# Adjacency product of a graph layer in two-part fp32r: each piece's low pass is put behind the high passes of the next piece

## The chip, the cores and the metric

One Trainium2 chip, all eight cores of it. The time is device time in microseconds of the slowest core; a kernel's figure is the median of its runs. The profile is of one execution, and its page shows that execution's slowest core, here core 6.

## What is computed

```python
h = jnp.maximum(_layernorm(x, axis=-1), 0.0)
h_items = item_feat @ W_item.T + b_item          # 10000 x 128
b = h @ W_user.T + b_user                        # 10000 x 128
out = x + jax.nn.relu(adj @ h_items + b)         # adj 10000 x 10000
```

All tensors are float32. Nearly all of the work and of the traffic is `adj @ h_items`.

## The kernel before

Each core takes 1250 of the 10000 users (rows of the adjacency), so it reads 1250 x 10000 floats, some 50 MB. The adjacency comes transposed: a tile is 128 items (partitions) by 1250 users (columns). There are 78 whole tiles and a tail of 16 items. Three PSUM tiles, `sums[0]` to `sums[2]`, of 512, 512 and 226 user columns, accumulate over all tiles.

A unit of work is a *piece*. Pieces 0 to 71 are one whole tile each. The last six tiles are cut by bank: pieces 72 to 74 hold two tiles each of bank 0's columns, 75 to 77 two tiles each of bank 1's, and 78, 79, 80 hold three, two and one tiles of bank 2's. So bank 0 is finished first, then bank 1, then bank 2.

Precision comes from splitting in two. ScalarE (ACT) writes the high part of a piece into `high_ring` (L316), VectorE (DVE) subtracts it from the raw piece and writes the low part into `low_ring` (L374). The same is done with h_items (`h_high`, `h_low`, in groups of six tiles). TensorE (PE) then makes three passes over a piece, each of three matmuls for a whole tile (512, 512 and 226 columns), all of them issued by line L448:

- the first high pass, `high_ring` with the weights `h_high`, which waits for ACT,
- the second high pass, `high_ring` with `h_low`,
- the low pass, `low_ring` with `h_high`, which waits for DVE.

Below, H56, h56 and L56 stand for these three passes of piece 56. In a trace row the first two differ in their last name, and the low pass names `low_ring`.

Every engine's order is written out by hand as a loop over pieces. PE has other work among the pieces: every six tiles twelve matmuls (six products, two records each) that make the next group of h_items (`multiply_items`, L441), the transposes of the normalised users ahead of pieces 8, 10 and 12 (L478), the user product ahead of piece 18 (L517) and the tail product ahead of piece 24 (L512). ACT copies each round of those transposes out (L340) right after it has split piece 8, 10 or 12, and until then splits nothing more. SP issues all DMAs; a piece's load waits only for the slot in `a_ring` (12 units), which the low part's subtraction on DVE frees. `low_done`, `high_done` and `piece_used` count pieces; `piece_used` is raised by the last matmul of a low pass, and ACT's ring has 8 units, DVE's 6:

```python
if pieces_before(i, HIGH_UNITS):
    act.wait_ge(piece_used, pieces_before(i, HIGH_UNITS))
...
if pieces_before(i, LOW_UNITS):
    dve.wait_ge(piece_used, pieces_before(i, LOW_UNITS))
```

`finish_bank` (L383) on DVE waits until all passes of a bank are counted, applies the relu and adds x, and SP stores the bank (L301). For bank 0 it stands in DVE's order behind the subtraction of piece 75, for banks 1 and 2 behind that of the last piece. Before the change PE already leaves the low passes of the last three pieces (78 to 80) to its very end.

Of the kernel before, what the change touches and what calls it, by code (L numbers as in the profile page):

```python
# [28 lines left out]
BANKS = len(WIDTHS)  # L29
# [10 lines left out]
LAST_PIECE = []  # L40
# [110 lines left out]
def product_cols(piece, tile, b):  # L151

    at = (tile - piece.tiles[0]) * piece_width(piece) + BANK_AT[b] - BANK_AT[piece.banks[0]]
    return at, at + WIDTHS[b]
# [13 lines left out]
def build(nc, adj_blocks, adj_tail, x_rows, item_groups, first_cols, later_cols, out):  # L168
    ctx = ExitStack()
    with ctx:  # L170
# [76 lines left out]
        def ring(tensor, units, i):  # L247

            at = i % units * UNIT
            return tensor[:, at:at + piece_cols(PIECES[i])]  # L250
# [4 lines left out]
        def group(tensor, slots, g):  # L255

            at = g % slots * GROUP_COLS
            return tensor[:, at:at + GROUP_SIZES[g] * HID]

        def item_loads(g):  # L260

            return g // ITEM_SLOTS + (1 if g % ITEM_SLOTS else 0)

        def round_groups(r):
            return range(r * ROUND, min((r + 1) * ROUND, XG))
# [4 lines left out]
        @block.sync  # L270
        def _(sp):
            def load_items(g):
                if g > ITEM_SLOTS:
                    sp.wait_ge(h_multiplied, g - ITEM_SLOTS + 1)
                sp.dma_start(group(item_ring, ITEM_SLOTS, g),  # L275
                             item_groups[g * P:(g + 1) * P, :]).then_inc(item_in[g % ITEM_SLOTS], 16)

            def load_pieces(load):
                pieces, cols = LOADS[load], load_cols(load)
                window = raw_window(pieces[-1])  # L280
                if pieces_before(pieces[-1], window):
                    sp.wait_ge(low_done, pieces_before(pieces[-1], window))
                source = adj_blocks[BLOCK_AT[load]:BLOCK_AT[load + 1]].rearrange("(p c) -> p c", p=P)[:, 0:cols]
                at = raw_at(pieces[0])
                sp.dma_start(a_ring[:, at:at + cols], source).then_inc(a_in[load % A_UNITS], 16)  # L285

            sp.dma_start(first[:, :], first_cols).then_inc(first_in, 16)  # L287
            sp.dma_start(xr[:, :], x_rows).then_inc(x_in, 16)  # L288
            sp.dma_start(later[:, :], later_cols).then_inc(later_in, 16)  # L289
            for load, pieces in enumerate(LOADS):  # L290
                for g in range(1, GROUPS):
                    if LOAD_BEFORE[g] in pieces:
                        load_items(g)
                load_pieces(load)
                if TAIL_LOAD in pieces:
                    sp.wait_ge(bias_row_set, 1)
                    sp.dma_start(tail_raw[0:TAIL, :], adj_tail).then_inc(tail_in, 16)
            for b in range(BANKS):
                sp.wait_ge(bank_finished, b + 1)
                cols = slice(BANK_AT[b], BANK_AT[b] + WIDTHS[b])  # L300
                sp.dma_start(out[:, cols], xo[:, cols]).then_inc(out_stored, 16)  # L301
            sp.wait_ge(out_stored, BANKS * 16)
# [124 lines left out]
        @block.tensor  # L427
        def _(pe):
            def multiply_items(g):

                if g >= 2:
                    pe.wait_ge(h_summed, g - 1)
                if g == 0:
                    pe.wait_ge(first_in, 16)
                    items = first_items
                else:
                    pe.wait_ge(item_in[g % ITEM_SLOTS], item_loads(g) * 16)
                    items = group(item_ring, ITEM_SLOTS, g)
                for k in range(GROUP_SIZES[g]):
                    cols = slice(k * HID, (k + 1) * HID)  # L440
                    last = nc.tensor.matmul(h_ps[g % 2][:, cols], items[:, cols], w_item, start=True, stop=True)  # L441
                last.then_inc(h_multiplied, 1)

            def product(i, tile, weights, moving, b, start=False, stop=False):
                g = GROUP_OF[tile]
                at = g % H_SLOTS * GROUP_COLS + (tile - GROUP_TILE[g]) * HID
                lo, hi = product_cols(PIECES[i], tile, b)
                return nc.tensor.matmul(sums[b][:, 0:WIDTHS[b]], weights[:, at:at + HID], moving[:, lo:hi],  # L448
                                        start=start, stop=stop)

            def multiply_high(i):

                piece = PIECES[i]
                g = GROUP_OF[piece.tiles[0]]
                a_high = ring(high_ring, HIGH_UNITS, i)
                pe.wait_ge(h_high_done, g + 1)
                pe.wait_ge(high_done, i + 1)
                for tile in piece.tiles:
                    for b in piece.banks:
                        product(i, tile, h_high, a_high, b, start=tile == 0)  # L460
                pe.wait_ge(h_low_done, g + 1)
                for tile in piece.tiles:
                    for b in piece.banks:
                        product(i, tile, h_low, a_high, b)

            def multiply_low(i):

                piece = PIECES[i]
                a_low = ring(low_ring, LOW_UNITS, i)
                pe.wait_ge(low_done, i + 1)  # L470
                for tile in piece.tiles:
                    for b in piece.banks:
                        last = product(i, tile, h_high, a_low, b, stop=tile == TILES - 1)
                last.then_inc(piece_used, 1)

            def transpose_users(to, r):
                for k, g in enumerate(round_groups(r)):
                    last = nc.tensor.transpose(to[:, k * P:(k + 1) * P], xr[:, g * HID:(g + 1) * HID], ident)  # L478
                return last

            def warm_up(count):

                for _ in range(count):
                    nc.tensor.matmul(aux[:, 0:WIDTHS[0]], warm[:, 0:P], warm[:, :],  # L484
                                     start=True, stop=True)

            pe.wait_ge(warm_ready, 1)
            warm_up(WARM)
            multiply_items(0)
            pe.wait_ge(x_in, 16)  # L490
            pe.wait_ge(later_in, 16)
            for r in range(ROUNDS):
                transpose_users(sums[r], r).then_inc(x_t_done, 1)
            nc.tensor.matmul(aux[0:TAIL_COLS, 0:HID], item_tail_t, w_item, start=True, stop=True).then_inc(tail_multiplied, 1)
            pe.wait_ge(x_t_copied, ROUNDS)
            for i in range(N_PIECES):
                for g in range(1, GROUPS):
                    if H_BEFORE[g] == i:
                        multiply_items(g)
                for r in range(ROUNDS):  # L500
                    if NORMAL_ROUNDS[r] == i:
                        pe.wait_ge(normal_done, r + 1)
                        if r == 0:
                            pe.wait_ge(tail_weights_done, 1)
                        else:
                            pe.wait_ge(user_done, r)
                        transpose_users(aux, r).then_inc(normal_t_done, 1)
                if i == TAIL_PRODUCT:
                    pe.wait_ge(tail_weights_done, 1)
                    pe.wait_ge(tail_in, 16)  # L510
                    for b in range(BANKS):
                        nc.tensor.matmul(sums[b][:, 0:WIDTHS[b]], tail_weights[0:TAIL_ROWS, :],  # L512
                                         tail_raw[:, BANK_AT[b]:BANK_AT[b] + WIDTHS[b]], start=False, stop=False)
                if i == USER_PRODUCT:
                    pe.wait_ge(user_done, ROUNDS)
                    for b in range(BANKS):
                        nc.tensor.matmul(sums[b][:, 0:WIDTHS[b]], w_user,  # L517
                                         user_t[:, BANK_AT[b]:BANK_AT[b] + WIDTHS[b]], start=False, stop=False)
                multiply_high(i)
                if i <= LAST_PIECE[BANKS - 2]:  # L520
                    multiply_low(i)

            for i in range(LAST_PIECE[BANKS - 2] + 1, N_PIECES):
                multiply_low(i)
# [52 lines left out]
```

## Time and profile before

| what | value |
| --- | --- |
| median of 3 runs (lowest to highest) | 183.32 us (183.18 to 183.48) |
| the profiled execution's own time | 183.34 us |
| its span on the slowest core, core 6 | 181.6 us |
| spans of the eight cores | 179.2 to 181.6 us |
| busy on core 6: PE, DVE, ACT | 94%, 77%, 62% of the span |
| read from HBM per core | 56.11 MB |

The time of an execution is 1.8 us more than the longest span. A span runs from a core's first to its last instruction. PE's matmuls are pipelined, so the distance from one pass's start to the next pass's start tells its cost, not the duration printed in a row.

### The profile page before, as it was taken

The numbers are of one execution on the slowest core, as the hardware profiler recorded it, in microseconds if no ns is written. First come the engines' busy times: TensorE is split into PE (matmuls) and PEld (weight loads), VectorE is DVE, ScalarE is ACT, GpSimd is POOL, SyncE is SP. The second block draws the span as 40 slices with busy tenths as digits, with TensorE's granted clock in tenths as the row PEclk, the third lists the DMA queues.
The fourth block names the chain that finished last, engine by engine and source line by source line (L and its number), as shares of the span: only waits on it lengthen the run. The fifth ranks groups of instructions, "written<-read, shape, count | busy, mean of one in ns | idle before, by whom it ended". The sixth has DMA issues, their size and how long they took to land.

```text
span 181.6 us, 2409 instructions; the slowest of 8 cores (179.2 to 181.6 us)
## 1 busy us (share of the span) xinstructions
PE 170.1 (94%) x899; PEld 142.9 (79%) x899; DVE 139.3 (77%) x136; ACT 111.9 (62%) x113; POOL 0.2 (0%) x4
## 2 busy tenths in 40 slices
PE   6549599999999999999999999999999999999993
PEld 4538498897777887788888888888888888888882
DVE  3375397876799669628969979698888997988591
ACT  3081589746973765664756565666767676687730
POOL 0000000000000000000000000000000000000000
PEclk9987969999999999699999999999999999999999
DMA  6999999999999999999999999999999999999812
GB/s 188 240 324 319 326 346 333 328 330 343 336 336 334 339 331 338 349 342 328 346 322 321 332 351 343 321 354 333 342 327 294 359 347 331 327 334 316 283 60 83
DMA packets 10123, 56.90 MB, mean 313 GB/s; under 512 B 1136, under 2 KB 1648, under 8 KB 6400
## 3 DMA queue, kind: packets, MB, share of 16 engines
q1 hardware_dynamic: 10112, 56.76, 94.1%
q8 instruction: 7, 0.11, 0.2%
q14 instruction: 4, 0.03, 0.1%
HBM read 56.11 MB, written 0.64 MB: 313 GB/s over the span
## 4 chain that ended last, share of the span: by engine, by line
PE 83%; DMA 8%; ACT 2%; SPq 2%; DVE 2%; issue 1%; ACTq 0%
PE sums L448 71%; PE h_ps L441 9%; DMA a_ring<-adj_blocks 8%; ACT high_ring L316 2%; PE sums L512 1%; DVE low_ring L374 1%; PE sums L517 1%; SPq L285 1%; PE aux L478 1%; SPq L275 1%; DVE h_low L366 0%; SPq L289 0%; SPq L288 0%; DVE xo L383 0%; SPq L287 0%
## 5 line engine op out<-in xcount | busy, mean ns | idle before, releaser
L374 DVE TENSOR_TENSOR low_ring<-a_ring,high_ring 128x1250 fp32r<-128x1250 f32 (+3 forms) x81 | 111.2, 1407 | 20.1 <-ACT high_ring L316 19.7
L316 ACT ACTIVATE high_ring<-a_ring 128x1250 fp32r<-128x1250 f32 (+3 forms) x81 | 94.6, 1205 | 46.2 <-DMA a_ring<-adj_blocks 45.5
L448 PE MATMUL sums<-high_ring,h_high 128*128 128x512 f32 (+1 forms) x234 | 61.0, 367 | 4.7 <-ACT high_ring L316 4.7
L448 PE MATMUL sums<-low_ring,h_high 128*128 128x512 f32 (+1 forms) x234 | 59.6, 363 | 0.3 <-DVE low_ring L374 0.3
L448 PE MATMUL sums<-high_ring,h_low 128*128 128x512 f32 (+1 forms) x234 | 59.2, 360 | 0.0
L448 PEld LDWEIGHTS sums<-high_ring,h_high 128*128 128x128 f32 x234 | 39.4, 194 | 12.1 <-issue 5.9
L448 PEld LDWEIGHTS sums<-low_ring,h_high 128*128 128x128 f32 x234 | 39.1, 194 | 8.6 <-DVE low_ring L374 1.6
L448 PEld LDWEIGHTS sums<-high_ring,h_low 128*128 128x128 f32 x234 | 39.0, 193 | 7.2
L359 DVE TENSOR_TENSOR h_sum<-h_ps,first 128x768 f32<-128x768 f32 x13 | 12.4, 954 | 10.2 <-PE h_ps L441 10.1
L441 PE MATMUL h_ps<-first,item_ring 128*128 128x128 f32 x144 | 19.2, 287 | 0.0
L441 PEld LDWEIGHTS h_ps<-first,item_ring 128*128 128x128 f32 x144 | 18.2, 203 | 0.6
L366 DVE TENSOR_TENSOR h_low<-h_sum,h_high 128x768 fp32r<-128x768 f32 x13 | 12.4, 951 | 0.8 <-ACT h_high L309 0.8
L309 ACT ACTIVATE h_high<-h_sum 128x768 fp32r<-128x768 f32 x13 | 10.8, 834 | 2.7 <-DVE h_sum L359 2.7
L325 ACT ACTIVATE xo<-sums 128x512 f32<-128x512 f32 (+1 forms) x3 | 1.4, 526 | 7.1 <-PE sums L478 7.1
L395 DVE BATCH_NORM_STATS2 stats<-xr 128x6 f32<-128x128 f32 x10 | 2.1, 281 | 4.6 <-DMA xr<-x_rows 4.6
L484 PE MATMUL aux<-warm 128*128 128x512 f32 x7 | 3.4, 651 | 1.5 <-DVE warm L389 1.5
L340 ACT ACTIVATE user_t<-aux 128x512 f32<-128x512 f32 (+1 forms) x3 | 1.6, 528 | 4.8 <-PE aux L478 4.8
L348 ACT ACTIVATE xr<-xr,shift,rstd 128x128 f32<-128x128 f32 x10 | 4.1, 481 | 0.0
L383 DVE SCALAR_TENSOR_TENSOR xo<-sums,xo 128x512 f32<-128x512 f32 (+1 forms) x3 | 1.8, 589 | 2.6 <-PE sums L448 2.6
L484 PEld LDWEIGHTS aux<-warm 128*128 128x128 f32 x7 | 2.1, 324 | 2.0 <-DVE warm L389 1.5
L478 PE MATMUL sums<-later,xr 128*128 128x128 f32 x10 | 1.3, 275 | 1.9 <-DMA later<-later_cols 1.9
L478 PEld LDWEIGHTS sums<-later,xr 128*128 128x128 f32 x10 | 1.1, 141 | 2.0 <-issue 2.0
(24 smaller groups left out, 19.4 us busy)
## 6 DMA issues: line engine op xcount, KB each, us to landing
a_ring<-adj_blocks SPq DMA_DIRECT2D x29, 1250.0 KB, 19.5
a_ring<-adj_blocks SPq DMA_DIRECT2D x14, 625.0 KB, 9.1
item_ring<-item_groups SPq DMA_DIRECT2D x12, 384.0 KB, 19.8
a_ring<-adj_blocks SPq DMA_DIRECT2D x6, 512.0 KB, 6.7
xr<-x_rows SPq DMA_DIRECT2D x1, 640.0 KB, 6.1
first<-first_cols SPq DMA_DIRECT2D x1, 512.0 KB, 3.8
out<-xo SPq DMA_DIRECT2D x2, 256.0 KB, 2.1
a_ring<-adj_blocks SPq DMA_DIRECT2D x1, 339.0 KB, 5.9
```

The costliest lines, as they stand in the source:

```text
L275: sp.dma_start(group(item_ring, ITEM_SLOTS, g), item_groups[g * P:(g + 1) * P, :]).then_inc(item_in[g % ITEM_SLOTS], 16)
L309: nc.scalar.activation(group(h_high, H_SLOTS, g), group(h_sum, SUM_SLOTS, g), ACT.Copy).then_inc(h_high_done, 1)
L316: nc.scalar.activation(ring(high_ring, HIGH_UNITS, i), raw(i), ACT.Copy).then_inc(high_done, 1)
L348: last = nc.scalar.activation(rows, rows, ACT.Relu, bias=shift[:, g:g + 1], scale=rstd[:, g:g + 1])
L359: nc.vector.tensor_tensor(group(h_sum, SUM_SLOTS, g).rearrange("p (t h) -> p t h", t=n), h_ps[g % 2][:, 0:n * HID].rearrange("p (t h) -> p ...
L366: nc.vector.tensor_tensor(group(h_low, H_SLOTS, g), group(h_sum, SUM_SLOTS, g), group(h_high, H_SLOTS, g).bitcast(F32), ALU.subtract).then ...
L374: nc.vector.tensor_tensor(ring(low_ring, LOW_UNITS, i), raw(i), ring(high_ring, HIGH_UNITS, i).bitcast(F32), ALU.subtract).then_inc(low_do ...
L395: last = nc.vector.bn_stats(stats[:, g, :], xr[:, g * HID:(g + 1) * HID])
L441: last = nc.tensor.matmul(h_ps[g % 2][:, cols], items[:, cols], w_item, start=True, stop=True)
L448: return nc.tensor.matmul(sums[b][:, 0:WIDTHS[b]], weights[:, at:at + HID], moving[:, lo:hi], start=start, stop=stop)
L478: last = nc.tensor.transpose(to[:, k * P:(k + 1) * P], xr[:, g * HID:(g + 1) * HID], ident)
L484: nc.tensor.matmul(aux[:, 0:WIDTHS[0]], warm[:, 0:P], warm[:, :], start=True, stop=True)
```

## The change

PE's loop issues, behind the two high passes of piece i, the low pass of piece i-1 in place of that of piece i. Low passes 0 to 77 all move back by one place; those of 78 to 80 stay where they were, at the end. What stands ahead of a piece's high passes in the loop (the product of the next h_items group, the transposes, the user and the tail product) now also stands ahead of the low pass of the piece before. No instruction is added or removed, and the other engines' orders are unchanged.

```diff
                 multiply_high(i)
-                if i <= LAST_PIECE[BANKS - 2]:
-                    multiply_low(i)
+                if 0 < i <= LAST_PIECE[BANKS - 2] + 1:
+                    multiply_low(i - 1)
 
             for i in range(LAST_PIECE[BANKS - 2] + 1, N_PIECES):
                 multiply_low(i)
```

PE's order at the start of the program, the difference from before to after; the first rows are the second high pass of piece 0, the last ones the first high pass of piece 1:

```order
 L448 MATMUL sums<-high_ring,h_low 128x512 x2
 L448 MATMUL sums<-high_ring,h_low 128x226
-L448 MATMUL sums<-low_ring,h_high 128x512 x2
-L448 MATMUL sums<-low_ring,h_high 128x226
 L448 MATMUL sums<-high_ring,h_high 128x512 x2
 L448 MATMUL sums<-high_ring,h_high 128x226
```

Piece 0's low pass has gone from between the pieces. From here to piece 71 the rows read the same as before, since a row does not say which piece a ring's slot holds, but each low pass is that of the piece before, and everything else stands one low pass (two rows) earlier: the transposes ahead of piece 12 are row 80 where they were row 82.

PE's order at the end of the program before, from the first high pass of piece 77 to the first high pass of piece 79:

```order
L448 MATMUL sums<-high_ring,h_high 128x512 x2
L448 MATMUL sums<-high_ring,h_low 128x512 x2
L448 MATMUL sums<-low_ring,h_high 128x512 x2
L448 MATMUL sums<-high_ring,h_high 128x226 x3
L448 MATMUL sums<-high_ring,h_low 128x226 x3
L448 MATMUL sums<-high_ring,h_high 128x226 x2
```

And after the change, the same stretch (the low pass in its third row is piece 76's):

```order
L448 MATMUL sums<-high_ring,h_high 128x512 x2
L448 MATMUL sums<-high_ring,h_low 128x512 x2
L448 MATMUL sums<-low_ring,h_high 128x512 x2
L448 MATMUL sums<-high_ring,h_high 128x226 x3
L448 MATMUL sums<-high_ring,h_low 128x226 x3
L448 MATMUL sums<-low_ring,h_high 128x512 x2
L448 MATMUL sums<-high_ring,h_high 128x226 x2
```

Bank 1's last low pass, L77, has moved behind the high passes of piece 78, which are bank 2's. In the same way bank 0's last one, L74, now stands behind the two high passes of piece 75.

## Rows read from the trace of the kernel before

**Rows 1.** The page: busy time and share of TensorE on core 6.

```profile
PE 170.1 (94%) x899; PEld 142.9 (79%) x899; DVE 139.3 (77%) x136; ACT 111.9 (62%) x113; POOL 0.2 (0%) x4
```

**Rows 2.** Span and mean granted clock of two cores.

```profile
core 4: 181.0 us, clock 0.991
...
core 6: 181.6 us, clock 0.972
```

**Rows 3.** Core 4, chain that ended last: start us, us, what.

```profile
116.91 18.66 DMA a_ring<-adj_blocks
...
135.59 1.26 ACT high_ring L316
```

**Rows 4.** Core 6, timeline of PE: L1, H2, h2, L2.

```profile
17.16 0.74 PE L448 MATMUL sums<-low_ring,h_high 128*128 128x512 f32 x3
...
21.33 0.81 PE L448 MATMUL sums<-high_ring,h_high 128*128 128x512 f32 x3 [2.08 <-ACT high_ring L316]
21.98 0.73 PE L448 MATMUL sums<-high_ring,h_low 128*128 128x512 f32 x3
22.73 1.32 PE L448 MATMUL sums<-low_ring,h_high 128*128 128x512 f32 x3
```

**Rows 5.** Core 6, timeline of PE: h11, transposes, h13, H14, h14, items.

```profile
43.39 0.74 PE L448 MATMUL sums<-high_ring,h_low 128*128 128x512 f32 x3
...
44.82 0.38 PE L478 MATMUL aux<-later,xr 128*128 128x128 f32 x2
...
47.54 0.74 PE L448 MATMUL sums<-high_ring,h_low 128*128 128x512 f32 x3
...
48.98 0.74 PE L448 MATMUL sums<-high_ring,h_high 128*128 128x512 f32 x3
49.55 0.74 PE L448 MATMUL sums<-high_ring,h_low 128*128 128x512 f32 x3
...
51.22 1.51 PE L441 MATMUL h_ps<-first,item_ring 128*128 128x128 f32 x12
```

**Rows 6.** Core 4, timeline of PE: L55, H56, h56, items.

```profile
135.45 0.73 PE L448 MATMUL sums<-low_ring,h_high 128*128 128x512 f32 x3
136.99 0.82 PE L448 MATMUL sums<-high_ring,h_high 128*128 128x512 f32 x3 [0.80 <-ACT high_ring L316]
137.64 0.73 PE L448 MATMUL sums<-high_ring,h_low 128*128 128x512 f32 x3
...
139.06 1.51 PE L441 MATMUL h_ps<-first,item_ring 128*128 128x128 f32 x12
```

**Rows 7.** Core 4, timeline of PE: h68 and H69.

```profile
161.33 0.74 PE L448 MATMUL sums<-high_ring,h_low 128*128 128x512 f32 x3
...
162.59 0.74 PE L448 MATMUL sums<-high_ring,h_high 128*128 128x512 f32 x3
```

**Rows 8.** Core 6, timeline of ACT: the splits of pieces 56 and 57.

```profile
134.48 2.39 ACT L316 ACTIVATE high_ring<-a_ring 128x1250 fp32r<-128x1250 f32 x2 [1.56 <-DMA a_ring<-adj_blocks]
```

**Rows 9.** Core 6, timeline of PE: H56.

```profile
137.60 0.74 PE L448 MATMUL sums<-high_ring,h_high 128*128 128x512 f32 x3
```

**Rows 10.** Core 6, timeline of DVE: the adds of banks 0 and 2.

```profile
172.30 0.69 DVE L383 SCALAR_TENSOR_TENSOR xo<-sums,xo 128x512 f32<-128x512 f32 x1 [1.64 <-PE sums L448]
...
178.48 0.40 DVE L383 SCALAR_TENSOR_TENSOR xo<-sums,xo 128x226 f32<-128x226 f32 x1 [1.00 <-PE sums L448]
```

**Rows 11.** Core 6, windows; behind POOL stand granted clock, DMA share, GB/s.

```profile
20.00:30.00 10.00, 8.65 (x40) 7.52 (x41) 8.76 (x8) 8.74 (x12) 0.00 (x0) 0.83 0.99 337
...
70.00:80.00 10.00, 10.00 (x38) 7.31 (x38) 6.79 (x6) 5.28 (x5) 0.00 (x0) 0.83 0.99 344
```

**Rows 12.** Core 4, windows: the stretch from 20 to 30 us.

```profile
20.00:30.00 10.00, 9.30 (x55) 7.69 (x54) 8.56 (x8) 8.61 (x12) 0.00 (x0) 1.00 0.98 333
```

**Rows 13.** Cores 4 and 6, timeline of PE: H10, the same row on both.

```profile
40.58 0.81 PE L448 MATMUL sums<-high_ring,h_high 128*128 128x512 f32 x3
```

## The prediction

> **What bounds the kernel now.** I read the page first: TensorE is busy for 94% of core 6's span, no other engine comes near [rows 1]. That invites the belief that PE is the bound and that any wait taken out of it is a gain. So I looked next at the spans of the cores and at the chain of waits of the two slowest. Core 6 has 181.6 us at a mean clock of 0.972, core 4 has 181.0 us at 0.991 [rows 2], and they are slow for different reasons. Core 4's chain goes through a load: a piece's DMA ends at 135.57, ACT splits it from 135.59, and PE starts H56 as soon as that is done [rows 3]. Everything PE saved before that point is lost there, because the piece arrives when it arrives. In the same view core 6's chain holds nothing but PE's own work from L14 on, with no load in it; it got there by losing clock (below). So there are two kinds of core: one bound by the last piece that PE had to wait for, one bound by PE's own sum of work. The change is to be costed on both, and the slower result counts.
>
> **What the change does, in one rule.** PE's work is the same. Call B the length of a low pass: from h14's start back to H14's, 49.55 - 48.98 = 0.57 us, which I write as 0.575, half of the 1.15 of two passes [rows 5]. When PE meets a stall that some arrival ends, the old order has the low pass of the piece before already behind it; the new order still owes it. From that stall on PE has 0.575 more to do. Against this stand the waits of low passes for DVE, which vanish: the low pass now comes two passes (1.15 us) later. So per core the change is +0.575 for the last stall that an arrival ends, minus all low-pass waits behind that stall.
>
> **Core 6, bound by PE.** Its decisive stall is the 2.08 us ahead of H2. In that idle time the old order had already done L1 (17.16 to 17.74); the new one does it after H2 [rows 4]: +0.575. Then the low-pass waits that go. Ahead of L2: 22.73 - 21.98 is 0.75 where an unhindered pass takes 0.575: -0.17 [rows 4]. Around L11: from h11's start to the transposes 44.82 - 43.39 = 1.43 against 1.15: -0.28. Around L13: 48.98 - 47.54 = 1.44: -0.29. Around L14: 51.22 - 49.55 = 1.67: -0.52 [rows 5]. The excess over the wait itself, some 0.1 each, is the weight load that can't run ahead. These waits are linked: ACT copies out the transposes of round 2 before it splits piece 13, and the transposes come right behind L11. Since they come 0.28 earlier, the split of 13 comes earlier too, and the gain is passed on. It does not pass whole to H14: PE would be there 0.17 + 0.28 + 0.29 = 0.74 early, ACT's split of piece 14 only 0.17 + 0.28 = 0.45. So H14, which PE before reached without waiting, can get a new wait: between 0 (if the split had that much slack) and 0.29, the difference. I take the middle, rounded up for the weight load behind a wait, +0.16. Sum of the waits: -1.26 + 0.16 = -1.10; with the pass owed, **-0.5 us**. Does the data let it? Behind piece 14 the high passes run 1.10 us earlier than before. The tightest piece is 56: ACT starts its split at 134.48 [rows 8], and on core 4 the high pass follows the split's start by 136.99 - 135.59 = 1.40 [rows 3, 6], so core 6 could start H56 at 135.88. It starts at 137.60 [rows 9]. 1.7 us of slack cover 1.1.
>
> **Core 4, bound by a piece.** H56 starts at 136.99 in either order. Before, L55 was done by then (it started at 135.45) and PE idled; now it follows h56: +0.575. L56's wait goes: 139.06 - 137.64 = 1.42 against 1.15: -0.27 [rows 6]. Further on L68 waited too: 162.59 - 161.33 = 1.26: -0.11 [rows 7]. Sum **+0.2 us**. The gains around pieces 11 to 14 exist here as well and are eaten by a longer wait ahead of H56.
>
> **The end.** DVE's add of bank 0 waits for L74, and L74 now stands behind two more passes of two matmuls, 0.93 us (four matmuls of 512 columns at 0.575 x 512/1250 = 0.235 each). DVE's five last subtractions and the add of bank 1 queue behind it, and behind these the add of bank 2. Before, DVE idled 1.00 us ahead of that last add [rows 10]; 0.93 of it is now used. That is nearly all of the cover; gone, it would cost the excess. L76 and L77 move back by as much as their inputs. Bank 1's store is issued 0.9 later and now overlaps the last store: between 0 and 256 KB at the 333 to 344 GB/s of the windows [rows 11, 12], 0.8 us. The two are issued in a row, so I take 0.1, near the lower end: bank 1's store starts about one add, 0.69 us [rows 10], ahead of the last one, so little of its 0.8 us is left to share.
>
> **Other moves.** Slots: `piece_used` comes 1.15 us later per piece, 2.5 where the items' products stand between. ACT's split of 56 starts 137.60 - 134.48 = 3.1 us ahead of H56 on core 6, less than two pieces of 1.73 us [rows 8, 9], and the rings are 8 and 6 units deep: a cover of three pieces or more, so I cost it at nothing; gone, each late slot would delay a load's issue, and the DMA queues are full (0.98 to 0.99 busy [rows 11, 12]), so even that would not delay an arrival at once.
>
> **The sum** for this execution: core 4 181.0 + 0.2 + 0.1 = 181.3, core 6 181.6 - 0.5 + 0.1 = 181.2. The slowest goes from 181.6 to 181.3, its time from 183.34 to 183.0; the profiled time is that of the median (183.32). In an execution in which no core is of core 6's kind, the slowest is one bound by a piece, and goes up by 0.3, to 183.6. Core 6 came to its kind by chance: from 70 to 80 us its clock was 0.83 of full on average [rows 11], that is 3.4 us at the 1.2 GHz level, a loss of 1.7 us, though PE was working all the while. The runs of before lie within 0.3 us of one another, so both kinds must give nearly the same maximum. Between 183.0 and 183.6 I take 183.2, nearer to the execution that was seen: **no change**. A measurement of this kernel tells 0.2% (0.37 us) from no change: below 182.95 is faster, above 183.69 slower.
>
> **The rivals.**
>
> *PE-bound everywhere* (faster). If arrivals are a little earlier than in this trace, the last stall before H56 vanishes, and every core takes core 6's sum: -0.5, 182.8 us. For it speaks that core 6 shows 1.7 us of slack [rows 8, 9]; against it core 4's chain [rows 3]. The Trainium skill (Perfetto Trace Analysis, Roofline) gives 358 GB/s as a core's share of HBM when both cores of a pair use it; the windows here show 333 to 344, so the trace does not reach it. By the page's figure, an estimate, the pieces would come 5% sooner and this rival would be the outcome.
>
> *The pass owed is paid late, and the end has no cover* (slower). The mechanism is a stall ended by an arrival among the last pieces, where no low-pass wait follows that could pay back. Core 4's H69 had little to spare already [rows 7]. Then the price is the whole 0.575; bank 0's add, late against PE as worked out, and the overlapping stores add up to 0.3: +0.9 at most, 183.9 to 184.2 us. It decides from the point at which core 4 stays the slowest and pays more than 0.37.
>
> *The clock.* The idle time ahead of H2 grows from 2.08 by one pass to some 2.65 us on core 6, as L0 stands where L1 stood. After that stall core 6 had a clock of 0.83 from 20 to 30 us [rows 11], core 4 one of 1.00 [rows 12]. Yet both start H10 at 40.58 [rows 13]: ACT's own chain of splits and normalising floors this stretch, and a second slow spell there costs nothing. I expect 0; bound above by 1.7 us if it fell later, where no such floor is. That would give 184.9. The Trainium skill (TensorE: Matmul & The Clock Gate, Why this matters for your kernels) warns that idle gaps between bursts of matmuls send the engine back to its lower rate. By that rule more executions have a slow spell after the gap; by the rows it costs nothing there.
>
> *Nothing moves at all*, because both kinds balance: this is inside my forecast.
>
> **Chances.** No change within 0.2%: 0.66. PE-bound, faster: 0.15. Slower: 0.19, of which the owed pass with the end holds 0.15 and the clock 0.04. The range leaves out part of the clock case and the far ends of the others: 182.8 to 183.9; the likeliest case alone has 183.0 to 183.6.
>
> **What would show it.** In the changed kernel's profile: PE's waits for `low_ring` gone on every core; waits for `high_ring` ahead of H11 and H13 kept, a small new one ahead of H14; H15 about 1.1 us earlier on core 6's kind of core; the wait ahead of H56 longer by 0.8 to 1.1 us on core 4's kind, and longer or new ones ahead of H44 and H50; DVE's idle time ahead of its last add down from 1.0 to about 0.1 us. I am wrong if the arrivals themselves shift, if the wait ahead of H56 is not the last one on most cores, or if the last add waits for DVE.

## The result, and the profile after

| | before | changed |
| --- | --- | --- |
| median of 19 runs each | 183.10 us | 183.66 us |
| lowest | 182.48 us | 183.04 us |
| ratio, 95% interval | | 1.0034 (1.0021 to 1.0048) |
| span of the slowest core in the profile | 181.6 us (core 6) | 182.1 us (core 4) |

The change makes the kernel slower by a third of a per cent, 0.6 us. Two later comparisons of the same kernel on other chips gave 1.0017 and 1.0024 (below). Runs in which some cores had a much lower clock (here one of the 19 changed ones, 199 us, two cores at 0.854) stay out of every ratio.

The page of the changed kernel, busy time, and the chain that ended last by engine (the slowest core is 4 now). PE is less of both:

```profile
PE 168.0 (92%) x899; PEld 140.8 (77%) x899; DVE 139.4 (77%) x136; ACT 111.7 (61%) x113; POOL 0.2 (0%) x4
...
PE 53%; DMA 36%; SPq 4%; ACT 3%; DVE 2%; issue 1%; DVEq 0%; ACTq 0%
```

Spans and clocks of four cores of the changed kernel, against [rows 2]:

```profile
core 0: 180.9 us, clock 0.972
...
core 4: 182.1 us, clock 0.981
core 5: 181.1 us, clock 0.972
core 6: 179.7 us, clock 0.981
```

Core 0's PE timeline, around the stretch of [rows 5] (H10, h11, transposes, h13, H14, h14, items, H15; columns are start and duration in us):

```profile
40.41 0.81 PE L448 MATMUL sums<-high_ring,h_high 128*128 128x512 f32 x3
...
43.22 0.73 PE L448 MATMUL sums<-high_ring,h_low 128*128 128x512 f32 x3
...
44.37 0.38 PE L478 MATMUL aux<-later,xr 128*128 128x128 f32 x2
...
47.09 0.74 PE L448 MATMUL sums<-high_ring,h_low 128*128 128x512 f32 x3
...
48.33 0.80 PE L448 MATMUL sums<-high_ring,h_high 128*128 128x512 f32 x3
48.97 0.74 PE L448 MATMUL sums<-high_ring,h_low 128*128 128x512 f32 x3
...
50.11 1.51 PE L441 MATMUL h_ps<-first,item_ring 128*128 128x128 f32 x12
51.37 0.82 PE L448 MATMUL sums<-high_ring,h_high 128*128 128x512 f32 x3
```

Two of the three gaps are down to the bare two passes of 1.15 us: 44.37 - 43.22 = 1.15 behind h11, where there was 1.43, and 50.11 - 48.97 = 1.14 behind h14, where there was 1.67. Behind h13 it is 48.33 - 47.09 = 1.24 where there was 1.44: 0.09 is left, the new wait ahead of H14. H14 itself then takes 48.97 - 48.33 = 0.64 us to the next pass where 0.57 is usual, so the new wait costs 0.16 in all. The early gain is there as it was worked out. The other sign that was named is there too: none of the 24 profiled cores of this kernel shows a wait of PE for `low_ring`.

Core 4's PE timeline around piece 56, against [rows 6] (L54, H56, h56, L55, items):

```profile
135.57 0.73 PE L448 MATMUL sums<-low_ring,h_high 128*128 128x512 f32 x3
137.14 0.81 PE L448 MATMUL sums<-high_ring,h_high 128*128 128x512 f32 x3 [0.84 <-ACT high_ring L316]
137.78 0.74 PE L448 MATMUL sums<-high_ring,h_low 128*128 128x512 f32 x3
138.36 0.74 PE L448 MATMUL sums<-low_ring,h_high 128*128 128x512 f32 x3
138.94 1.50 PE L441 MATMUL h_ps<-first,item_ring 128*128 128x128 f32 x12
```

The stall is still there, and the low pass behind it (L55) is now the one that the idle time ahead of H56 would have held. The chain of the same core runs through that piece's load as [rows 3] did. It also has a short break at 165.97, ahead of H71, which the chain before does not have:

```profile
116.59 19.14 DMA a_ring<-adj_blocks
...
135.75 1.25 ACT high_ring L316
...
152.17 13.81 PE sums L448 x72
165.97 0.11 issue
166.08 12.88 PE sums L448 x66
178.97 0.02 issue
178.99 0.39 DVE xo L383
```

And the end on core 4, DVE's adds and subtractions and SP's stores (a group's duration runs from its first start to its last end):

```profile
173.76 0.69 DVE L383 SCALAR_TENSOR_TENSOR xo<-sums,xo 128x512 f32<-128x512 f32 x1 [1.70 <-PE sums L448]
...
174.37 3.97 DVE L374 TENSOR_TENSOR low_ring<-a_ring,high_ring 128x1024 fp32r<-128x1024 f32 x5
174.48 5.30 SPq L301 DMA_DIRECT2D out<-xo  x3
...
178.26 1.12 DVE L383 SCALAR_TENSOR_TENSOR xo<-sums,xo 128x512 f32<-128x512 f32 x2
```

The 1.00 us in which DVE idled ahead of the last add [rows 10] are down to 0.05: bank 1's and bank 2's adds are one group now. So the last two stores are issued 0.47 us apart (mean over the eight cores) where it was 1.28. The last one takes longer to land. Core 4's stores by DMA issues (count, size, us from issue to landing), before:

```profile
out<-xo SPq DMA_DIRECT2D x1, 113.0 KB, 1.9
```

and after the change:

```profile
out<-xo SPq DMA_DIRECT2D x1, 113.0 KB, 2.3
```

Single cores scatter (core 6 of the kernel before has 2.3 too), so the text below goes by means over many cores.

### The profile page after: what moved, and what is told of

Same layout as the page of the kernel before. It is cut to its first block, busy times and chain, and to the rows that moved or that the text cites. A ratio compares the mean times of both kernels' runs of the same rounds, so it can differ in the third digit from the quotient of the medians.

```text
span 182.1 us, 2409 instructions; the slowest of 8 cores (179.0 to 182.1 us)
## 1 busy us (share of the span) xinstructions
PE 168.0 (92%) x899; PEld 140.8 (77%) x899; DVE 139.4 (77%) x136; ACT 111.7 (61%) x113; POOL 0.2 (0%) x4
## 4 chain that ended last, share of the span: by engine, by line
PE 53%; DMA 36%; SPq 4%; ACT 3%; DVE 2%; issue 1%; DVEq 0%; ACTq 0%
PE sums L448 45%; DMA a_ring<-adj_blocks 36%; PE h_ps L441 5%; ACT high_ring L316 3%; SPq L285 2%; DVE low_ring L374 2%; PE sums L512 1%; PE sums L517 1%; SPq L275 1%; PE aux L478 0%; SPq L289 0%; SPq L288 0%; DVE xo L383 0%; SPq L287 0%; DVE h_sum L359 0%
## 5 line engine op out<-in xcount | busy, mean ns | idle before, releaser
L448 PE MATMUL sums<-high_ring,h_low 128*128 128x512 f32 (+1 forms) x234 | 58.6, 357 | 0.0
L448 PE MATMUL sums<-low_ring,h_high 128*128 128x512 f32 (+1 forms) x234 | 58.3, 357 | 0.0
L448 PEld LDWEIGHTS sums<-high_ring,h_high 128*128 128x128 f32 x234 | 38.9, 191 | 15.1 <-issue 9.2
L448 PEld LDWEIGHTS sums<-low_ring,h_high 128*128 128x128 f32 x234 | 38.5, 191 | 7.0
```

## The experiments

The runs fall into four groups: control, early, end_old and middle; again, end_only and end_old2; bank0_late, all_but_74, lag_two and lag_2_to_14; store_late, small_store and again2. Each group has a chip of its own, and on it its own runs of the kernel before. The expectations speak of theory A (a stall that an arrival ends leaves one pass owed), B (the end of the program costs), C (the start costs clock), D (the chips differ), E (DVE's queue at the end), E2 (the last two stores overlap) and F (late stalls). In seven kernels the loop reads as follows, and only the condition `LATE` differs:

```diff
+LATE = lambda i: ...
                 multiply_high(i)
-                if i <= LAST_PIECE[BANKS - 2]:
+                if i > 0 and LATE(i - 1):
+                    multiply_low(i - 1)
+                if i <= LAST_PIECE[BANKS - 2] and not LATE(i):
                     multiply_low(i)
```

With each ratio stands the mean span of the eight cores over all of the run's executions, as a difference from the same for the kernel before on that chip (its standard error is some 0.1 us). It is steadier than the slowest core.

**control**: the kernel before, as it is.

> The kernel before, unchanged, so that the spans and clocks of all eight cores are to be had over several executions. Every theory expects the ratio 1.000. It gives the mean span of the eight cores (one execution so far: 180.3 us on average, against 180.8 us over eighteen executions of the changed kernel), and the share of cores with a slow spell of the clock near 73 us (1 of 8 in the profile of before, 3 of 8 in that of after).

Ratio 0.9994 (0.9976 to 1.0012), mean span +0.1 us. So 0.1 us in the mean span is noise. Four of its eight profiled cores have a slow spell (a stretch at the 1.2 GHz level) near 73 us, where the profile of before had one.

**early**: `LATE = lambda i: i < 15`.

> Only the low passes of pieces 0 to 14 stand behind the next piece's high passes; at piece 15 two low passes follow each other and the old order goes on. Theory A (a stall that an arrival ends leaves one low pass, 0.575 us, owed): nothing is owed at H50, H56 or later, while the waits around pieces 11 to 14 are gone; cores bound by an arrival 0, cores bound by PE -0.4 us, the mean span of the cores -0.1 to -0.3, the time 0 to -0.4 us, never slower. Theory B (the end: late adds of the banks and overlapping stores): 0, the end is that of before. Theory C (the longer idle stretch ahead of piece 2 or the new order there costs clock): as the whole change, +0.5 us.

Ratio 0.9962 (0.9941 to 0.9984), mean span -0.24 us. The mean span is as theory A had it; the time, 0.7 us by the ratio, gained more than its 0 to 0.4. Theory C is out, since this kernel has the same start as the changed one.

**end_old**: `LATE = lambda i: i < 71`, and the same kernel once more on another chip as **end_old2**.

> Low passes 0 to 70 stand behind the next piece's high passes; at piece 71 two low passes follow each other, and the last nine pieces have the old order. Theory A: nearly all of the whole change's loss, +0.3 to +0.5 us, since the stalls at H50 and H56 and those up to H71 still leave a pass owed. Theory B: 0, or -0.3 us, since the stores and adds are those of before. Theory C: +0.5.

> The kernel that gives the new order up for the last nine pieces, once more, on the chip of the two others. If theory B holds it is again -0.8 us against the kernel before and 1.0 to 1.4 us faster than the changed kernel; if theory D holds the two differ by no more than 0.2 us.

Ratios 0.9955 (0.9936 to 0.9975) and 0.9992 (0.9972 to 1.0012), mean span -0.35 and -0.01 us. Theory A had expected most of the loss here, and there is none. Taken together, 71 of the 78 moved passes do no harm; the loss is behind piece 71. The second run is hardly distinct from no change, and it meets neither expectation made for it: it is 0.15 us below the kernel before, not 0.8, and 0.46 us below the changed kernel on its chip, not 0.2.

**middle**: `LATE = lambda i: 15 <= i < 71`.

> Only the low passes of pieces 15 to 70 stand behind the next piece's high passes. Theory A: on cores bound by an arrival +0.2 to +0.575 us as in the whole change; on cores bound by PE 0, as no stall that an arrival ends lies in the stretch; without the early gain these can only be as slow as before, so the time is +0.3 to +0.6 us. Theory B and theory C: 0.

Ratio 1.0004 (0.9984 to 1.0024), mean span +0.20 us. The mean span is at the lower end of theory A. The time (+0.07 us) is not: +0.3 to +0.6 was expected. On cores that stall last ahead of H56, PE's end came 41.50 to 41.55 us behind H56's start; in the old order it is 41.19 to 41.30.

**again** and, on a third chip, **again2**: the changed kernel unchanged.

> The changed kernel once more, unchanged, beside the other three of this call on one chip. If the first comparison holds, +0.3 to +0.6 us against the kernel before. Theory A (a stall ended by an arrival leaves one low pass owed) now has to explain why the kernel that gives the order up only for the last nine pieces was 0.8 us faster than the kernel before; theory B (the end) says that the whole difference of 1.0 to 1.4 us between the two lies behind piece 71. Theory D (the two comparisons were made on different chips or at different times, and the changed kernel differs by less) expects this run between -0.8 and 0 us.

> The changed kernel, unchanged, beside the two others on one chip, since its two comparisons so far (+0.34% and +0.17%) allow anything from 0 to 0.9 us. Theory E2 with theory A expects +0.3 to +0.6 us in the time, +0.3 in the mean span of the cores, span after PE's end 3.0 to 3.2 us.

Ratios 1.0017 (0.9997 to 1.0037) and 1.0024 (1.0006 to 1.0042), mean span +0.35 and +0.41 us.

**end_only**: `LATE = lambda i: 71 <= i <= LAST_PIECE[BANKS - 2]`.

> Only the low passes of pieces 71 to 77 stand behind the next piece's high passes; up to there the old order. Theory B: the end costs by itself, +1.0 to +1.4 us. Theory A: 0 to +0.1 us (a pass of 0.46 us is owed only on cores that stall among pieces 72 to 76), and 0.1 from the two stores that now overlap. In the profile both agree that DVE no longer idles before its last add.

Ratio 1.0019 (0.9994 to 1.0044), mean span +0.28 us. Less than theory B's 1.0 to 1.4, but nearly the whole loss of the changed kernel on that chip, from seven moved passes. PE's own end section does not account for it in the changed kernel: from H71's start to PE's end it takes 12.24 us in either order where nothing stalls (0.575 taken off for the pass owed). What differs is behind PE's end. There are two fixed pieces, 0.46 us to the issue of the last store and 0.38 from its landing to the end of the span, and between them the last store's own time. Its mean over the profiled cores is 1.98 and 1.95 us in before and control, and 2.09, 2.45 and 2.38 in the three profiles of the changed kernel. The worst is core 0 of again:

```profile
out<-xo SPq DMA_DIRECT2D x2, 256.0 KB, 2.3
out<-xo SPq DMA_DIRECT2D x1, 113.0 KB, 3.0
```

end_only itself fits this less well. Its last store takes 2.04 us on average, only 0.08 more, with the stores 0.55 us apart. But three of its eight cores stall ahead of H74 or H76 and take 12.87 to 13.41 us from H71's start to PE's end. So its loss is only in part that of the stores, and one profile does not tell how it is shared out.

**bank0_late**: `LATE = lambda i: i == LAST_PIECE[0]`, the low pass of piece 74 alone.

> One low pass alone is moved: that of piece 74, bank 0's last, stands behind the two high passes of piece 75. Theory E (the end's price is a queue on DVE: bank 0's add comes 0.93 us later, DVE's five last subtractions and bank 1's add queue behind it, so bank 1's store is issued only some 0.5 us ahead of bank 2's and the last store lands later): the gap between the two last stores' issues falls from 1.35 to about 0.5 us, the last store takes 2.2 instead of 2.0 us, PE's end stays; +0.2 to +0.3 us in the mean span of the cores, +0.1 to +0.3 in the time. Theory F (the end's price is the pass owed at stalls among pieces 72 to 77): 0, as only one stall in seven can owe it.

Ratio 1.0034 (1.0012 to 1.0056), mean span +0.76 us. Slower as expected, but not by the way expected: the stores stay 1.25 us apart. PE itself loses 0.8 us (13.03 to 13.04 us from H71 to its end on seven cores, 13.46 on core 5, instead of 12.24). On core 0, h76 and L76:

```profile
171.89 0.63 PE L448 MATMUL sums<-high_ring,h_low 128*128 128x512 f32 x2
173.03 0.73 PE L448 MATMUL sums<-low_ring,h_high 128*128 128x512 f32 x2 [0.52 <-DVE low_ring L374]
```

From h76's start to L76's 1.14 us pass instead of 0.47. Bank 0's add holds up DVE's subtraction of piece 76, and L76, which was not moved, waits. In the changed kernel L76 has moved along and has its cover. So this run shows that bank 0's add holds up DVE's queue, not what that costs in the changed kernel.

**all_but_74**: `LATE = lambda i: i <= LAST_PIECE[BANKS - 2] and i != LAST_PIECE[0]`.

> The changed kernel with one low pass put back: that of piece 74 stands where it stood before the change. Theory E: the gap between the last two stores' issues is back to more than 1 us and the last store at 2.0 us, the kernel is 0.2 to 0.4 us faster than the changed one, so -0.2 to +0.1 us against the kernel before. Theory F: as the changed kernel, +0.3 to +0.5.

Ratio 0.9980 (0.9957 to 1.0004), mean span -0.08 us, beside +0.35 and +0.41 for the changed kernel on two other chips. One low pass put back takes the loss away, as theory E had it. The last stores are 1.04 us apart and the last one takes 1.86 us.

**store_late**: PE, ACT and DVE as before the change; SP holds bank 1's store back.

```diff
                 sp.wait_ge(bank_finished, b + 1)
+                if b == 1:
+                    sp.wait_ge(piece_used, N_PIECES - 1)
```

> The kernel before, with PE's, ACT's and DVE's orders untouched; only bank 1's store is held back on SP until the low pass of piece 79 is done, so that it is issued some 0.5 to 0.8 us ahead of bank 2's instead of 1.35. Theory E2 (the end's price is the overlap of the two last stores, not PE and not DVE): the last store lands 2.2 to 2.4 us after its issue instead of 2.0, the mean span of the cores +0.2 to +0.4 us, the time +0.2 to +0.5. If the overlap costs nothing, 0.

Ratio 1.0038 (1.0019 to 1.0057), mean span +0.86 us. No low pass is moved, and the last stores are 0.47 us apart as in the changed kernel. The last one takes 2.25 us on average over the cores, as theory E2 had it. Core 1:

```profile
out<-xo SPq DMA_DIRECT2D x2, 256.0 KB, 2.5
...
out<-xo SPq DMA_DIRECT2D x1, 113.0 KB, 2.9
```

The 0.3 us that the last store is longer do not make up the 0.7 us of the time. From its landing to the end of the span there are 0.61 us on every core instead of 0.38, but the time does not follow that: it lies 1.54 us above the longest span and not 1.78. So some 0.4 us of the time stay open, and only the 0.3 us may be put down to the two stores.

**small_store**: the changed kernel, which stores 128 of bank 1's 512 columns.

```diff
-                cols = slice(BANK_AT[b], BANK_AT[b] + WIDTHS[b])
+                cols = slice(BANK_AT[b], BANK_AT[b] + (WIDTHS[b] if b != 1 else 128))
```

> The changed kernel, but of bank 1's 512 output columns only the first 128 are stored, so 64 KB instead of 256; the other columns are left out. Theory E2: the last store finds less traffic of the one before it and lands in 1.8 to 2.0 us, the kernel is 0.2 to 0.4 us faster than the changed one, so -0.1 to +0.2 against the kernel before. If it isn't the stores' overlap, it is as slow as the changed kernel, +0.3 to +0.5.

Ratio 1.0009 (0.9993 to 1.0026), mean span +0.07 us, beside +0.41 us for the changed kernel on that chip. The stores are issued as close together as in the changed kernel; with a quarter of the traffic in the first, most of the loss is gone and the last one takes 2.07 us, where again2 has 2.38. The intervals of the two kernels' ratios overlap; the mean spans differ by 0.34 us, about three times the error of the difference (0.11).

**lag_two**: in pieces 15 to 70 the low pass stands two pieces behind.

```diff
+DUE = lambda i: min(i + 2, 71) if 15 <= i < 71 else i
                 multiply_high(i)
-                if i <= LAST_PIECE[BANKS - 2]:
-                    multiply_low(i)
+                for k in range(i + 1):
+                    if k <= LAST_PIECE[BANKS - 2] and DUE(k) == i:
+                        multiply_low(k)
```

> The low passes of pieces 15 to 70 stand two pieces behind instead of one (start and end as before the change). Theory A (what is owed at a stall that an arrival ends is paid in full later): on cores whose last stall is the one ahead of H56, from H56's start to PE's end 42.07 us, where one piece of lag gave 41.50 and the old order 41.20; the mean span of the cores +0.2 to +0.4 us above that of the one with a lag of one piece, the time +0.4 to +0.8 us against the kernel before. If the lag is free otherwise (low passes are only ever done in time that would be idle), both stay at 41.2 to 41.5 and the time at 0 to +0.1 us.

Ratio 1.0009 (0.9985 to 1.0032), mean span +0.42 us. On core 4, H56 and the last group of low passes:

```profile
136.26 0.82 PE L448 MATMUL sums<-high_ring,h_high 128*128 128x512 f32 x3 [0.28 <-ACT high_ring L316]
...
177.50 0.83 PE L448 MATMUL sums<-low_ring,h_high 128*128 128x226 f32 x6
```

177.50 + 0.83 - 136.26 = 42.07, as expected to the hundredth, where one piece of lag gives 41.50. Three more cores have 42.06. The distance alone proves little, as two cores with no stall there have 41.99: the passes held back stand behind H56 in any case. What makes them a cost is that H56 can't start earlier. The two cores without a stall take 125.85 and 125.87 us from H15 to PE's end, no more than core 6 before the change (125.96); those that stall ahead of H56 and not again take 125.98 to 126.45, and the mean span is 0.2 us above that of middle (on another chip, each against the kernel before). That agrees with each held-back pass being paid in full. The time follows it less than the mean span: +0.17 us, where +0.4 to +0.8 was expected.

**lag_2_to_14**: `LATE = lambda i: 2 <= i < 15`.

> Only the low passes of pieces 2 to 14 stand behind the next piece's high passes; L0 and L1 stay, so that L1 still fills the idle time ahead of H2, and at piece 15 the old order resumes. By theory A this is the gain without any of the price: H15 about 1.0 us earlier against H10 as with the lag from piece 0, but nothing owed from H2 on, so on cores bound by PE -0.9 to -1.1 us instead of -0.5, on cores bound by an arrival 0. Time -0.6 to -1.0 us, 0.1 to 0.3 better than with pieces 0 and 1 moved too. If what is owed at H2 costs nothing (the stretch up to H10 being set by ACT), the two are equal.

Ratio 0.9965 (0.9946 to 0.9983), mean span -0.31 us. It gains as much as early does, and no more (-0.64 us by the ratio, the lower end of what was expected); that leaving L0 and L1 in place is worth a further 0.1 to 0.3 us can't be seen. H15 comes 10.97 us behind H10 (mean of eight cores), as in early (10.99) and not as before (11.90). The waits it has taken away are the same; what was owed at H2 in early did not show in the time.

## Why the prediction was wrong, point by point

**The step that failed** is a term of the sum: the end, taken at 0.1 us. The mechanism was named (bank 0's add late, DVE's last idle time used up, bank 1's store overlapping the last one), and so were the bounds, 0 to 0.8. The choice near the lower end was wrong. Behind PE's end the spans have 2.80 us in the old order (two profiles, 16 cores) and 3.15 us in the changed kernel (three profiles, 24 cores): +0.35, all of it in the last store, 1.96 to 2.31 us. The eight profiles with the old end, 64 cores, have the same 1.97 (1.88 to 2.18 by profile, where the changed kernel has 2.09 to 2.45). I had reasoned that bank 1's transfer would be nearly over when the last store begins. small_store shows that it isn't: a quarter of that traffic gives back 0.3 us; and in store_late the last store is 0.3 us longer by the overlap alone.

With 0.35 for 0.1 the forecast of 183.2 us becomes 183.45, 0.13 above the 183.32 of before. Measured were +0.3 to +0.6 in the three comparisons. The rest lies in the weighing of the two kinds of core, which put PE's part of the slowest core at -0.2 us. In the mean PE's part was none: PE ends at 177.45 us in the changed kernel and at 177.53 before, with an error of 0.2. The 183.66 us lie inside the stated 182.8 to 183.9, but "no change" was not what happened.

**Core 6, bound by PE, -0.5 us.** The waits around L11, L13 and L14 went as worked out, and the new one ahead of H14 came at its size (0.16). From H10 to H15 the sum was -1.09 + 0.16 = -0.93; measured 10.96 on core 0 against 11.90, -0.94. From H15 to PE's end such a core takes 126.47 us where core 6 took 125.96: +0.51, the pass owed. Together -0.43. The -0.17 ahead of L2 should not have been in the sum: it lies in the stretch up to H10 of which the prediction says itself that ACT's chain floors it.

**Core 4, bound by a piece, +0.2 us.** On the six cores of the changed kernel that stall ahead of H56 and not again, PE's end comes 41.47 to 41.48 us behind H56's start, against 41.19 to 41.30 before: +0.2 to +0.3, as forecast. Core 4 itself took 41.81, +0.5, because of the short second stall ahead of H71. The wait ahead of H56 was to grow by 0.8 to 1.1 us; it went from 0.80 to 0.84 [rows 6], as most of the gain was already lost in a new stall ahead of H50.

**The choice between the kinds.** I saw one core of eight with a slow spell near 73 us and treated core 6's kind as chance. Over sixteen profiles 54 of 128 cores have such a spell, so nearly every execution has some (one profile of the sixteen has none). In the changed kernel 14 of 24 have it, and but for one they don't wait ahead of H56; the ten others all do. So the wait ahead of H56 was not the last one on most cores, which I had named as a sign of being wrong. In the mean the gain of the first kind and the loss of the second cancel. On the slowest core this stays open: in four of the five profiles of the two kernels it has the spell, and by -0.43 + 0.35 it should not have become slower; yet the time rose by as much as the mean span.

**The clock.** In the first 30 us a core spends 3.0 to 3.8 us at the 1.2 GHz level in the profiles of the old order and 5.1 to 6.4 us in the three of the changed kernel. That costs nothing that shows: early has 4.7 us of it, with the same moved start, and is faster. The reason given for it did not hold. The idle time ahead of H2 did not grow by a pass: it is 1.28 us on average in before and control and 0.88 in the changed kernel, where H1, which never waited before, waits 0.48 us. By the Trainium skill (TensorE: Matmul & The Clock Gate, Why this matters for your kernels) idle gaps between bursts of matmuls bring the lower rate. The trace agrees in that core 6's slow spell between 20 and 30 us [rows 11] came behind 2.08 us of idle time [rows 4]; the added slow time has no added idle time to go with it, and near 73 us PE had none at all.

**The rivals.** "The pass owed is paid late, and the end has no cover" was on the right side; it had 0.15 of the 0.19 for slower. Its main part, a late stall with the whole pass to pay, befell few: five of the 24 cores stall once more among pieces 70 to 76 and take 0.2 to 0.6 us longer from H56 to PE's end than the rest, and four of the 16 cores in the old order also lose 0.3 to 0.7 us behind H71. Its small part, 0.3 us for the end, is what happened. "PE-bound everywhere" did not happen, but early and the first end_old show gains of the size that it gave.

**Slots.** Taken at nothing, and nothing was found: on core 4 of the changed kernel ACT and DVE show one wait each that is put down to PE's passes, 0.17 us ahead of the split of piece 76 and 1.20 us ahead of the subtraction of piece 71. The first needs L68, which was over long before; the second ends as that piece's own split ends. Neither is a slot.

## What to carry to other kernels

In this kernel, moving work behind a wait pays only up to the last stall that an arrival ends: by lag_two, what was held back is then paid in full. So hold back where engines wait for each other (here pieces 0 to 14, worth 0.35%), and go back to the old order before the stretch in which loads set the pace. Ahead of any reordering near the end, follow each bank's last pass through the queue of the engine that drains it to the issue of its store; two stores half a microsecond apart cost 0.35 us here, more than the reordering gained.

## What the runs showed of the hardware that was not expected

- A store of 113 KB issued 1.3 us behind one of 256 KB lands 1.96 us after its issue on average (up to 2.6); issued some 0.45 us behind it, 2.31 us (up to 3.0). In end_only the mean was 2.04 at 0.55 us, so the size of the effect is not settled.
- TensorE's clock fell to the 1.2 GHz level for a stretch near 73 us on 54 of 128 cores, though PE had work without a pause. What it did just before was the tail product, matmuls of 17 rows. All cores do that product, so it is not shown to be the cause. On core 6 of the kernel before, which had the spell, the items' product comes at 80.80 us; on core 4, which had none, at 79.22, with H24 at 73.94 on both: a cost of 1.6 us. Core 6 and then core 4 (tail product, H24, items' product):

```profile
71.65 2.36 PE L512 MATMUL sums<-tail_raw,tail_weights 17*128 17x512 f32 x6
73.94 1.33 PE L448 MATMUL sums<-high_ring,h_high 128*128 128x512 f32 x3
...
80.80 1.40 PE L441 MATMUL h_ps<-first,item_ring 128*128 128x128 f32 x11
```

```profile
71.65 2.36 PE L512 MATMUL sums<-tail_raw,tail_weights 17*128 17x512 f32 x6
73.94 0.83 PE L448 MATMUL sums<-high_ring,h_high 128*128 128x512 f32 x3
...
79.22 1.51 PE L441 MATMUL h_ps<-first,item_ring 128*128 128x128 f32 x12
```

- A wait of PE for a semaphore costs some 0.07 us beyond itself: the first pass behind a stall takes 0.64 to 0.65 us where 0.575 is usual, as H56 at 137.14 and h56 at 137.78 above show.
